# Transformer layer on eight cores: the first operation of the ternary weights moves to GpSimd, with other staging places and another pace

## What was changed

Of the first ternary operations, three of four for gate and up and all of down go to GpSimd, as two products (by the inverse mean, then by 1.0) into int8; the clamp on VectorE follows two blocks later. There are four int8 buffers instead of two, and one buffer `RB` instead of two. The first 16 second loads of `up` go round 12 staging places instead of 8. The loads of `down` are held back by their place (22 and up) and no longer by their matrix, and released at step 230 instead of after the first attention half. The rows of the attention output for the projection have two buffers and are loaded two tiles ahead. The credit per pair of steps is 2 x 0.5, then 2 x 0.57, and 2 x 0.6 once the mean of gate is due, instead of 2 x 0.55, 2 x 0.75 and 2 x 0.95.

```diff
-    AT = alloc("AT", [128, 8, 128], BF16)[0]
+    AT = [alloc(f"AT{i}", [128, 7, 128], BF16)[0] for i in range(2)]
...
-    G1 = [alloc(f"G1{i}", [128, 1024], I8)[0] for i in range(2)]
+    G1 = [alloc(f"G1{i}", [128, 1024], I8)[0] for i in range(4)]
...
-    RB = [alloc(f"RB{i}", [128, 512], F32)[0] for i in range(2)]
+    RB = alloc("RB", [128, 512], F32)[0]
...
     order += [("tern", 0, k, k, False) for k in range(22)]
-    order += [("tern", 1, k, k % 8, True) for k in range(16)]
-    order += [("tern", 0, k, k % 8, True) for k in range(22, 24)]
+    ring = list(range(8)) + [18, 19, 20, 21]
+    order += [("tern", 1, k, ring[k % 12], True) for k in range(16)]
+    order += [("tern", 0, 22, 4, True), ("tern", 0, 23, 5, True)]
...
-            if hold[0] and w == 2:
+            if hold[0] and s_ >= 22:
                 return
...
             if kind == "sum":
+                while second:
+                    yield limit()
...
-            b = g1_n[0] % 2
+            b = g1_n[0] % 4
             g1_n[0] += 1
-            if w == 2:
-                t = act.do(lambda e, w=w, src=src, b=b: e.activation(
-                    G1[b][:, :], src[:, :], AF.Identity, bias=0.0, scale=wst[:, 8 * w + 2:8 * w + 3]),
-                    g1_tok[b], t_stat[w], load_tok.get(o))
-            else:
-                t = dve.do(lambda e, w=w, src=src, b=b: e.tensor_scalar(
-                    G1[b][:, :], src[:, :], wst[:, 8 * w + 2:8 * w + 3], 1.0, ALU.mult, ALU.min),
-                    g1_tok[b], t_stat[w], load_tok.get(o))
+            own = w < 2 and b == 3
+            t = (dve if own else pool).do(lambda e, w=w, src=src, b=b: e.tensor_scalar(
+                G1[b][:, :], src[:, :], wst[:, 8 * w + 2:8 * w + 3], 1.0, ALU.mult, ALU.mult),
+                g1_tok[b], t_stat[w], load_tok.get(o))
             used(o, t)
-            yield 0.05 if w == 2 else 0.8, None
-            extra = t_qkv_last[0] if w == 2 else None
-            g1_tok[b] = dve.do(lambda e, w=w, k=k, b=b: e.tensor_scalar(
-                W_sb[w][:, k, :], G1[b][:, :], -1.0, 1.0, ALU.max, ALU.min, saturate=False), t, extra)
-            t_tern[(w, k)] = g1_tok[b]
-            yield 0.75, None
+            if own:
+                yield 0.8, None
+            second.append((w, k, b, t))
+            if len(second) > 2:
+                yield limit()
+        while second:
+            yield limit()
+    second = deque()
+    def limit():
+        w, k, b, t = second.popleft()
+        g1_tok[b] = dve.do(lambda e: e.tensor_scalar(
+            W_sb[w][:, k, :], G1[b][:, :], -1.0, 1.0, ALU.max, ALU.min, saturate=False),
+            t, t_qkv_last[0] if w == 2 else None)
+        t_tern[(w, k)] = g1_tok[b]
+        return 0.75, None
...
-            RC[:, :].rearrange("r (k c) -> r k c", c=1).broadcast_to([128, 16, 32])), t2, u_free[b])
+            RC[:, :].rearrange("r (k c) -> r k c", c=1).broadcast_to([128, 16, 32])), t2, u_free[1 - b])
...
-            pace = 0.55 if 0 not in t_red else 0.75 if ast[0] < 230 else 0.95
+            pace = 0.5 if ast[0] < 40 else 0.57 if 0 not in t_red else 0.6
...
-    for i in range(0, 256, 2):
+    for i in range(0, 252, 2):
...
+            load_at(1)
+        if i == 230:
+            hold[0] = False
+            for s_ in range(22, 30):
+                stage_tok[s_] = t_qkv_last[0]
+            load_more()
         if i in (242, 244):
             proj_half(0, i // 2 - 121)
+            if i == 244:
+                load_at(2)
...
-    load_at(1)
-    hold[0] = False
-    for s_ in range(22, 30):
-        stage_tok[s_] = t_qkv_last[0]
-    load_more()
...
+                while totals:
+                    totals.pop()(7)
...
                 load_at(8)
+                load_at(9)
...
-                if t + 1 != 8:
-                    load_at(t + 1)
+                if t + 2 < 16 and (t + 2) // 8 == t // 8:
+                    load_at(t + 2)
...
-            need_weights(2, 31)
+            if t == 0:
+                for k in range(32):
+                    need_weights(2, k)
```

More of the change, by code:

```diff
@@ L145, in build @@
     AO7 = alloc("AO7", [128, 1024], BF16)[0]
-    AT = alloc("AT", [128, 8, 128], BF16)[0]
-    blo, _ = alloc("blo", [128, 1024], BF16, at=off[0] - 2048)
+    AT = [alloc(f"AT{i}", [128, 7, 128], BF16)[0] for i in range(2)]
+    blo, _ = alloc("blo", [128, 1024], BF16, at=off[0] - 3584)
     b3, _ = alloc("b3", [128, 1024], BF16)
@@ L310, in build @@
     order += [("tern", 1, k, k % 8, True) for k in range(24, 32)]
+    rest = [k for k in range(32) if not 8 <= k < 14]
     ring = [0, 1] + list(range(22, 30))
-    rest = [k for k in range(32) if not 8 <= k < 14]
     order += [("sum", 2, k, ring[n % 10], True) for n, k in enumerate(rest)]
@@ L328, in build @@
     t_red = {}
-    g1_tok = [None, None]
+    g1_tok = [None] * 4
     g1_n = [0]
@@ L600, in norm @@
         t3 = dve.do(lambda e: e.transpose(
-            RB[b][:, :].rearrange("r (k c) -> r k c", c=32),
-            RC[:, :].rearrange("r (k c) -> r k c", c=1).broadcast_to([128, 16, 32])), t2, u_free[b])
+            RB[:, :].rearrange("r (k c) -> r k c", c=32),
+            RC[:, :].rearrange("r (k c) -> r k c", c=1).broadcast_to([128, 16, 32])), t2, u_free[1 - b])
         def mult():
@@ L606, in mult @@
                 ao7_tok[qc] = u_free[b] = pool.do(lambda e: e.tensor_tensor(
-                    AO7[:, 512 * qc:512 * qc + 512], U_sb[b][:, :], RB[b][:, :], ALU.mult),
+                    AO7[:, 512 * qc:512 * qc + 512], U_sb[b][:, :], RB[:, :], ALU.mult),
                     pool.sem.tok(), t3, u_done_of[u], ao7_free[qc])
@@ L611, in mult @@
             t4 = u_free[b] = pool.do(lambda e: e.tensor_tensor(
-                AO[b][:, :], U_sb[b][:, :], RB[b][:, :], ALU.mult),
+                AO[b][:, :], U_sb[b][:, :], RB[:, :], ALU.mult),
                 pool.sem.tok(), t3, u_done_of[u], ao_free[b])
@@ L685, in load_at @@
         b = t % 2
-        atl_tok[t] = pool.dma(sem(f"atl{b}"), AT[:, 0:7, :], at_s[t, :, 0:7, :], at_free[0],
+        atl_tok[t] = pool.dma(sem(f"atl{b}"), AT[b][:, :, :], at_s[t, :, 0:7, :], at_free[b],
                               *[at_tok[(p, t // 4)] for p in range(7)])
@@ L723, in proj_half @@
             g = 4 * hf + j
-            src = AT[:, g, :] if g < 7 else AO7[:, 128 * (t % 8):128 * (t % 8) + 128]
+            src = AT[b][:, g, :] if g < 7 else AO7[:, 128 * (t % 8):128 * (t % 8) + 128]
             tp = pe.do(lambda e, g=g, j=j, src=src: e.matmul(
@@ L735, in proj_half @@
             return
-        at_free[0] = tp
+        at_free[b] = tp
         if t == 3 or t == 7:
@@ L1005, in need_weights @@
                 run_later(force=True)
+                while totals:
+                    totals.pop()(7)
+            assert not wdone[0] or (w, k) in t_tern
     for kind, t in seq:
```

## What the kernel has to compute

```python
# x: (8, 2048, 1024) f32; w_qkv (8,128,384), w_proj (8,128,128): grouped linears; 16 heads of 64
def _weight_quant(w):                    # w_gate, w_up (4096,1024), w_down (1024,4096)
    scale = 1.0 / clip(mean(abs(w)), 1e-05)
    return clip(round(w * scale), -1, 1) / scale
def _act_quant(x):
    scale = 127.0 / clip(max(abs(x), axis=-1), 1e-05)
    return clip(round(x * scale), -128, 127) / scale
def _bitlinear(x, w):
    return einsum('bsi,oi->bso', _act_quant(x), _weight_quant(w))

qkv  = grouped_linear(x, w_qkv, None)
attn = softmax(q * 64**-0.5 @ k^T);  a = grouped_linear(attn @ v, w_proj, b_proj)
x = layernorm(x + a)
x = layernorm(x + _bitlinear(silu(_bitlinear(x, w_gate)) * _bitlinear(x, w_up), w_down))
```

## The kernel as it stood

| | |
|---|---|
| median of 3 runs | 1289.11 us (1284.99 to 1289.66) |
| the profiled execution | 1290.59 us, its span on the slowest core 1289.0 us |
| spans of the eight cores | 1278.8 to 1289.0 us, granted clock 0.966 to 0.970 |
| busy in the span | PE 1149.7 (89%), DVE 911.7 (71%), ACT 616.9 (48%), POOL 117.4 (9%) |
| chain that ended last, by engine | PE 66%, DVE 13%, DMA 12%, ACT 5%, issue 4% |
| first ternary operation of gate and up, on VectorE (L434) | 64 times, 776 ns each |
| first ternary operation of down, on ScalarE (L430), 440 to 640 us | 32 times, 1157 ns each |
| sum of absolute values, on VectorE (L417) | 96 times, 1208 ns each |

### Its profile

How to read it: one execution, slowest core, us unless ns; L and a number is a source line. 1 busy time by engine, 2 the same in 40 slices (tenths; PEclk the granted TensorE clock), 3 DMA queues, 4 the chain that set the end, 5 groups by cost and what they waited for, 6 DMA issues and landing times.

```text
span 1289.0 us, 17877 instructions; the slowest of 8 cores (1278.8 to 1289.0 us)
## 1 busy us (share of the span) xinstructions
PE 1149.7 (89%) x6465; PEld 455.1 (35%) x6502; DVE 911.7 (71%) x1797; ACT 616.9 (48%) x679; POOL 117.4 (9%) x146
## 2 busy tenths in 40 slices
PE   3888998884898886599999999999999999999997
PEld 0333333321333222233333333333444444444443
DVE  4878889977899874474664547353789777977774
ACT  3798998884454487555555555554011111110110
POOL 1222112220001000010010001000000000000000
PEclk8999999997899898799999999999999999999999
DMA  8999934569799757242323223020523333233313
GB/s 237 307 326 316 325 102 158 176 195 318 239 250 226 208 138 241 90 92 65 92 70 78 86 39 117 5 70 1 145 89 81 89 82 99 72 89 66 82 34 82
DMA packets 129031, 179.74 MB, mean 139 GB/s; under 512 B 90033, under 2 KB 90801, under 8 KB 128946
## 3 DMA queue, kind: packets, MB, share of 16 engines
q1 hardware_dynamic: 120050, 149.52, 41.1%
q0 software_dynamic: 8896, 29.08, 7.4%
HBM read 127.41 MB, written 30.93 MB: 123 GB/s over the span
## 4 chain that ended last, share of the span: by engine, by line
PE 66%; DVE 13%; DMA 12%; ACT 5%; issue 4%; SPq 0%; POOL 0%; DVEq 0%; ACTq 0%; POOLq 0%
PE ps L802 32%; PE ps L897 16%; DMA stage<-wu 6%; PE ps L553 6%; PE ps L571 6%; PE ps L578 5%; ACT P L559 4%; DMA stage<-wd 3%; DVE asum L417 2%; DVE G L434 1%; ACT G L430 1%; DMA stage<-wg 1%; DMA stage<-xT 1%; DVE wgq L440 1%; DVE h L814 1%
## 5 line engine op out<-in xcount | busy, mean ns | idle before, releaser
L559 ACT ACTIVATE P<-ps 128x1024 bf16<-128x1024 f32 x512 | 492.5, 1021 | 236.6 <-PE ps L553 234.9
L808 ACT ACTIVATE T<-ps,tsc 128x512 f32<-128x512 f32 x128 | 88.0, 687 | 376.3 <-PE ps L802 330.5
L802 PE MATMUL ps<-wgq,xqT 128*128 128x512 fp8e4 x1024 | 249.2, 383 | 15.2 <-DVE hm L840 5.2
L802 PE MATMUL ps<-wuq,xqT 128*128 128x512 fp8e4 x1024 | 250.0, 384 | 8.7 <-DVE h L814 8.6
L897 PE MATMUL ps<-wdq,hqT 128*128 128x512 fp8e4 x1024 | 229.9, 380 | 1.3 <-DVE wdq L440 1.3
L571 PE MATMUL ps<-P,onesb 128*64 128x512 bf16 x1024 | 206.3, 399 | 14.2 <-DVE DT L594 14.2
L553 PE MATMUL ps<-Q,K 64*128 64x512 bf16 x1024 | 175.0, 389 | 44.1 <-ACT P L559 34.7
L578 PE MATMUL ps<-P,V 128*64 128x512 bf16 x1024 | 199.9, 386 | 0.9 <-DVE RC L598 0.5
L802 PEld LDWEIGHTS ps<-wuq,xqT 128*128 128x128 bf16 x1024 | 97.0, 99 | 142.0 <-issue 35.3
L802 PEld LDWEIGHTS ps<-wgq,xqT 128*128 128x128 bf16 x1024 | 95.8, 98 | 144.9 <-issue 39.9
L897 PEld LDWEIGHTS ps<-wdq,hqT 128*128 128x128 bf16 x1024 | 97.4, 98 | 129.8 <-issue 17.8
(11 more groups left out here) (95 smaller groups left out, 703.1 us busy)
## 6 DMA issues: line engine op xcount, KB each, us to landing
stage<-wu SPq DMA_DIRECT2D x64, 512.0 KB, 12.2
stage<-wd SPq DMA_DIRECT2D x58, 512.0 KB, 5.5
stage<-wg SPq DMA_DIRECT2D x42, 512.0 KB, 19.1
stage<-xT SPq DMA_DIRECT2D x16, 512.0 KB, 13.6
XB<-x SPq DMA_DIRECT2D x16, 512.0 KB, 5.3
xp_s<-XB SPq DMA_DIRECT2D x16, 512.0 KB, 2.6
Y<-xp_s SPq DMA_DIRECT2D x16, 512.0 KB, 4.3
y<-Y SPq DMA_DIRECT2D x16, 512.0 KB, 2.6
```

The costliest lines, as they stand in the source:

```text
L559: exp_tok[i] = act.do(lambda e: e.activation(P_sb[i % 4][:, :], bank(sb, 2), AF.Exp, bias=-C0, scale=0.125), pv_tok.get(i - 4), t)
L802: tp = pe.do(lambda e, ic=ic, w=w, bk=bk: e.matmul(bank(bk), xqT[b][:, ic, :], W_sb[w][:, 8 * q + ic, sl], start=(ic == 0), stop=(ic == 7) ...
L808: ta = act.do(lambda e: e.activation(T[:, :], bank(gb), AF.Tanh, bias=0.0, scale=tsc[:, t:t + 1]), tp, T_free[k], sc_tok[t])
```

## Timing with the edit

The kernel needs nearly the same time, 0.26% less.

| | before | changed |
|---|---|---|
| median | 1287.57 us | 1284.68 us |
| ratio to before | 1 | 0.9974, 95% interval 0.9967 to 0.9981 |
| span of the profiled execution, slowest core | 1289.0 us | 1283.1 us |

The account below looks back on a forecast made before the run. The prediction took TensorE as nearly always busy outside two stretches, at the end of the first attention half and before the first down matmuls. Gains of 13 + 18 + 3 - 6 = 28 us gave 1261 us, range 1238 to 1290.

Parts of the forecast that it names:

- 13 of the 19.6 us at the end of the first half come back: End of first attention half: of 19.6 us TensorE idle while late gate and up loads fill the DMA engines, 13 return.
- 18 of the 32 us ahead of the first down matmuls: Before the first down matmuls: of 26.3 us TensorE idle plus 6 us from lower clock, 18 return as down begins earlier.
- VectorE's relief, 3 us: First attention half: VectorE loses 48 x 0.78 = 37 us of work, so its backlog delays the Exps less, gaining 3 us.
- I charge 6 us for the contention: 80 blocks on GpSimd, about 1.08 us each, many under a clamp, can hold VectorE up: 6 us lost.
- The pessimistic case: Each of 80 GpSimd operations holds VectorE 1.2 us, 96 us against 37 saved; Q, K, V copies queue; near 1305 us.
- the case between: Whole kernel: time within 0.5% of before, chance 0.10, between faster by over 0.5% (0.74) and slower (0.16).
- The rivals: Not in the forecast; later theories without chances: early down loads crowd DMA engines, or new paces pack too much weight work.

## Looking back

### Why the forecast of 28 us gave 3.3 us

**Main cause.** The first ternary operations on GpSimd relieved VectorE of nothing, because the two engines hold each other up. VectorE gave up 48 operations, 37 us, and was busy for 917.5 us instead of 911.7. Between 200 and 330 us its own first operations grew from 786 to 1813 ns and its clamps (the second operation, int8 to fp8) from about 770 to 1000 ns; with its waits for GpSimd a block cost VectorE 1.55 us, against 1.57 us before. The new pace charges 0.95 for it, so more blocks were packed beside each attention step at the full old price: between 200 and 260 us the exponentials of the attention fell from 55 to 47, and the first gate matmul, with which the feed-forward part starts, moved from 327.4 to 337.9 us. With GpSimd's operations cut to 64 of 1024 columns and all else kept, VectorE was busy for 875.3 us and the kernel took 1258.6 us, 28.8 us less than before. That this is nearly the 28 us forecast for the whole change is chance in part, for that kernel also has less work on GpSimd. With the first operations of gate and up back on VectorE at the old paces, the rest of the change took 1272.2 us, a ratio of 0.9876. And 50 operations added on GpSimd to the kernel before, whose results nobody reads, cost 14.1 us by themselves: clamps took 953 to 994 ns in the blocks that had one and 689 ns in the others.

**"13 of the 19.6 us at the end of the first half come back": wrong for this kernel.** The named hole did close (TensorE 8.88 us busy between 284 and 297 us instead of 2.33). But the first gate matmul behind it came 10.5 us later instead of 13 us earlier. A closed hole was taken for time gained, while the attention ahead of it could become slower. With the first operations of gate and up on VectorE and the old paces the first gate matmul starts at 313.6 us, 13.8 us earlier than before. So the rest of the change has the 13 us in it; whether the twelve places, the earlier rows for the projection or the shorter loop bring them, no run separates.

**"18 of the 32 us ahead of the first down matmuls": right in mechanism, somewhat high.** The stretch from the first gate matmul to the first down epilogue (VectorE taking up the first down matmuls) fell by 13.7 us. As the forecast had it, gate and up were ternary early (the last clamp of `up` starts at 318.6 instead of 362.8 us) and down came about 30 us earlier (its last sum starts at 417.8 instead of 446.8 us). The early release of its loads was not needed for that: with most of them held back, the last sum started at 417.0 us and the kernel took no longer. What the forecast missed is the price: the dense packing that brings down forward is what slowed the first half. With the first operations of gate and up on VectorE at the old paces the stretch fell by 3.0 us only, and the first half was 13.8 us shorter. With down's first operation back on ScalarE, 3.1 us of the gain went, by one profile.

**"VectorE's relief, 3 us": wrong sign.** There was no relief; VectorE's busy time rose from 911.7 to 917.5 us.

**"I charge 6 us for the contention": the term that failed.** One clamp of 1.94 us beside a GpSimd product of 1.28 us had been read in the trace of before, and 80 operations of 1.08 us were counted, but the stretching was not multiplied out over VectorE's work in the busy stretch. On VectorE it came to 42.2 us (917.5 against 875.3 us with GpSimd's operations cut short), 0.53 us for each of the 80, more than the 37 us given up. In the time of the kernel, cutting them short is worth 1284.7 - 1258.6 = 26.1 us, where 6 us were charged; a part of it may be GpSimd's own shorter work. The pessimistic case, 1.2 us for each operation, 96 us in all, and a time near 1305 us, was over twice too high for VectorE, and it was priced as if it cancelled every gain, though the rest of the change gains in any case. What came was the case between, a small gain within 0.5%, for which 0.10 stood.

**The rivals.** The early release of down delays the first transposed rows: held back, their wait shrank from 14.0 to 9.8 us, and the ratio of 0.9957 (0.9932 to 0.9981) can't be told from the change's 0.9974 (0.9967 to 0.9981). The dense pace: with the first operations of gate and up on VectorE and as many blocks per step as in the change, the kernel took 1276.0 and 1276.8 us, 4 us more than at the old paces and 8 less than the change. Between 200 and 260 us it ran 49 exponentials, against 58 at the old paces and 47 in the change. So of the 12 us lost against the old paces, the pace explains some 4 us and the move about 8; at the first gate matmul it is the other way round, 15.1 and 9.2 us.

**Open.** Why the change is 9.2 us behind that last run at the first gate matmul, while a block costs VectorE the same, was not taken apart; VectorE's 7.2 us of waits for GpSimd between 200 and 330 us, and the attention's products and transfers in GpSimd's queue, are candidates that no run isolates. Half of the first operations of gate and up on GpSimd, with a pace to match, wasn't tried.

### What to carry to other kernels

Before moving elementwise work from VectorE to GpSimd, look in the trace for a place where the two already overlap, and price the move by the stretched duration of what stays on VectorE, over all overlaps, and longest where GpSimd's operations follow one another without a gap. A work budget that steers a schedule has to be charged with that duration, not with the share that was moved. And judge a stage by the times of its milestones: a hole that closes in a fixed window may only mean that the work ahead of it became slower.

### What the runs showed of the hardware

- The hold-up is mutual: at their shortest the first operation takes 1107 ns on GpSimd (of 80) and the clamp 651 ns on VectorE (of 96); beside each other a clamp took 2.41 us and GpSimd's operation up to 2065 ns.
- VectorE gets no turn between operations that GpSimd runs one right after the other: at 241.59 us one of its operations lasted 4.11 us, through two products of together 2.21 us, a transfer issue of 0.59 us and a third product of 1.12 us, none of them longer than usual.
- GpSimd's issue of a transfer is part of this: the clamp of 2.41 us started during one (200.28 to 200.88 us) and lasted through another (201.99 us, 0.59 us).
- A small GpSimd operation is dear: 64 columns took 307 ns at the shortest, 1024 columns 1107 ns, so a sixteenth of the columns costs more than a quarter of the time.
- The sums of absolute values (`tensor_reduce`) kept means of 1206 to 1208 ns in every run. Of the 96, 36 to 44 ran beside some operation of GpSimd (a cast, a product of the attention, a transfer issue), none beside a ternary one; as far as these go, the rule of the Trainium skill, page "SBUF — State Buffer", section "Who interferes with whom", that they never contend on trn2, is borne out.
